# First weights at the head of both load queues, and 24 unread products on TensorE before the first pixels

**Profile.** How to read it: one execution, slowest core, us unless ns; L and a number is a source line. 1 busy time by engine, 2 the same in 40 slices (tenths; PEclk the granted TensorE clock), 3 DMA queues, 4 the chain that set the end, 5 groups by cost and what they waited for, 6 DMA issues and landing times.

```text
span 311.3 us, 7484 instructions; the slowest of 8 cores (306.2 to 311.3 us)
## 1 busy us (share of the span) xinstructions
PE 259.6 (83%) x3372; PEld 135.1 (43%) x3372; DVE 161.9 (52%) x237; ACT 122.2 (39%) x128; POOL 2.7 (1%) x10
## 2 busy tenths in 40 slices
PE   0366996999999999999999999999998966667560
PEld 0233662654654664664664765443333222212210
DVE  0351753745746755877876858754332234343431
ACT  0134343443344245145244343507756543332321
POOL 0100000000000000000000000000000000000000
PEclk9999999999999999999999999999999999999995
DMA  5999175555665673453662700005999999999995
GB/s 143 320 307 310 47 208 173 165 153 184 208 211 158 179 261 111 173 188 106 251 198 82 266 2 2 1 2 223 349 348 358 345 340 353 349 349 357 356 353 236
DMA packets 22543, 67.92 MB, mean 218 GB/s; under 512 B 1776, under 2 KB 1904, under 8 KB 18416
## 3 DMA queue, kind: packets, MB, share of 16 engines
q1 hardware_dynamic: 22016, 67.12, 64.5%
q10 hardware_dynamic: 496, 0.34, 0.4%
HBM read 33.89 MB, written 33.55 MB: 217 GB/s over the span
## 4 chain that ended last, share of the span: by engine, by line
PE 64%; DMA 22%; DVE 6%; ACT 3%; issue 2%; ACTq 1%; SPq 0%; DVEq 0%
PE gram_ps L290 23%; DMA out_steps<-out_s 19%; PE conv_ps L246 18%; PE out_ps L275 5%; PE conv_ps L267 5%; PE conv_ps L257 4%; PE conv_ps L339 3%; DMA w0T<-w_t 3%; DVE out_s L500 2%; ACT out_s L430 2%; PE out_ps L339 2%; PE inv_ps L310 1%; DVE turned L480 1%; DVE turned L491 1%; ACT r L402 1%
## 5 line engine op out<-in xcount | busy, mean ns | idle before, releaser
L290 PE MATMUL gram_ps<-turned 128*64 128x320 f32 x512 | 78.9, 438 | 3.7 <-DVE turned L480 2.4
L480 DVE STREAM_TRANSPOSE turned<-xs 128x1024 f32<-128x1024 f32 x64 | 75.3, 1217 | 4.1 <-DMA xs<-x_steps 4.1
L246 PE MATMUL conv_ps<-xs,w0T 32*64 32x256 f32 x2048 | 61.3, 386 | 14.1 <-DMA w0T<-w_t 12.7
L246 PEld LDWEIGHTS conv_ps<-xs,w0T 32*64 32x64 f32 x2048 | 47.3, 135 | 24.1 <-issue 15.0
L339 PE MATMUL conv_ps<-s_all,proj 64*128 64x512 f32 x168 | 45.2, 627 | 13.9 <-ACT out_s L430 13.7
L290 PEld LDWEIGHTS gram_ps<-turned 128*64 128x64 f32 x512 | 35.9, 137 | 38.1 <-issue 13.9
L402 ACT ACTIVATE r<-conv_ps,bn_bias,bn_scale 128x1024 f32<-128x1024 f32 x16 | 19.3, 1205 | 73.5 <-PE conv_ps L246 73.5
L430 ACT ACTIVATE out_s<-conv_ps 128x1024 f32<-128x1024 f32 x30 | 30.5, 1023 | 33.1 <-DMA out_steps<-out_s 24.6
L487 DVE TENSOR_TENSOR s_all<-r,o 128x1024 f32<-128x1024 f32 x16 | 19.5, 1221 | 34.9 <-ACT o L416 34.9
L416 ACT ACTIVATE o<-conv_ps,bn_bias,bn_scale 128x1024 f32<-128x1024 f32 x16 | 19.3, 1205 | 38.7 <-PE conv_ps L267 38.7
L491 DVE COPY turned<-out_ps 128x1024 f32<-128x1024 f32 x16 | 19.6, 1224 | 19.7 <-PE out_ps L275 19.7
(11 more groups left out here) (62 smaller groups left out, 99.0 us busy)
## 6 DMA issues: line engine op xcount, KB each, us to landing
xs<-x_steps SPq DMA_DIRECT2D x64, 512.0 KB, 7.6
out_steps<-out_s SPq DMA_DIRECT2D x32, 1024.0 KB, 7.6
w0T<-w_t ACTq DMA_DIRECT2D x4, 64.0 KB, 8.1
w<-w_t ACTq DMA_DIRECT2D x2, 32.0 KB, 7.1
vecs<-vec_cols ACTq DMA_DIRECT2D x1, 7.5 KB, 6.9
```

What stands on the lines that cost most here:

```text
L246: mm = nc.tensor.matmul(conv_ps[c * K:(c + 1) * K, i, 0:HALF], w0T[own, k, ct], xs[own, t % X_SLOTS, ct, k, c * HALF:(c + 1) * HALF], star ...
L290: mm = nc.tensor.matmul(gram_ps[c * K:(c + 1) * K, 0:GW], turned[:, t % 2, c * PER_HALF + q, C:GW], turned[:, t % 2, c * PER_HALF + q, :], ...
L480: nc.vector.transpose(turned[:, t % 2, own, 0:C].rearrange("p m (j b) -> p m j b", b=SIDE), xs[:, t % X_SLOTS].rearrange("p ct k (m a) -> ...
```

**Old kernel.**

| what | value |
|---|---|
| time, median of 3 runs | 314.28 us (312.49 to 316.11) |
| profiled execution, its own time | 313.11 us |
| span in the profile, slowest core | 311.3 us (306.2 to 311.3 over the cores) |
| PE busy | 259.6 us (83%) |
| DVE busy | 161.9 us (52%) |
| ACT busy | 122.2 us (39%) |
| chain that ended last | PE 64%, DMA 22%, DVE 6%, ACT 3% |
| granted TensorE clock, mean of a core | 0.987 to 0.991 |

**Reference program.**

```python
x: (16, 256, 128, 128) float32;  w0: (64, 256);  w1, w2: (64, 64)
residual = _bn_lrelu(_conv1x1(x, w0, b0), g0, be0, m0, v0)
out = _bn_lrelu(_conv1x1(residual, w1, b1), g1, be1, m1, v1)
out = _bn_lrelu(_conv1x1(out, w2, b2), g2, be2, m2, v2)
sub = out + residual
Vt = sub.reshape(b_, K, hw)
Vt = Vt / (L1_EPS + jnp.sum(jnp.abs(Vt), axis=2, keepdims=True))
mat = jnp.einsum('bkn,bjn->bkj', Vt, Vt)
mat_inv = jnp.linalg.inv(mat)
proj = jnp.einsum('bkj,bjn->bkn', mat_inv, Vt)
pf = jnp.einsum('bkn,bcn->bkc', proj, xf)
out = jnp.einsum('bkn,bkc->bcn', Vt, pf)
```

**Change tried.** The four loads of the first weights are split: two are issued on the sync queue ahead of the first pixels, two on the scalar queue ahead of the vectors. Between its wait for the identity and its wait for the first weights, TensorE computes 24 products of the identity with itself (64 of its columns as weights, 128 moving columns, float32) into the PSUM tile of the inverse, where nothing reads them.

```diff
+WARMING = 24
...
+        w0_rows = w0_t.rearrange("(b k) ct m -> b (k ct m)", k=SPACED)
...
+            for i in range(QUADS // 2):
+                sp.dma_start(w0T[i * SIDE:(i + 1) * SIDE].rearrange("b k ct m -> b (k ct m)"), w0_rows
+                             ).then_inc(w0_loaded, 16)
             for k in range(SPACED):
                 spaced_in(0, k).then_inc(first_loaded[k], 16)
...
             pe.wait_ge(ident_ready, 1)
+
+            for _ in range(WARMING):
+                nc.tensor.matmul(inv_ps[0:K, 0:P], ident[:, 0:K], ident[:], start=True, stop=True)
             pe.wait_ge(w0_loaded, 16 * QUADS)
...
         def _(act):
+            for i in range(QUADS // 2, QUADS):
+                act.dma_start(w0T[i * SIDE:(i + 1) * SIDE].rearrange("b k ct m -> b (k ct m)"), w0_rows
+                              ).then_inc(w0_loaded, 16)
             act.dma_start(vecs[:], vec_cols).then_inc(vecs_loaded, 16)
-            for i in range(QUADS):
-                act.dma_start(w0T[i * SIDE:(i + 1) * SIDE].rearrange("b k ct m -> b (k ct m)"),
-                              w0_t.rearrange("(b k) ct m -> b (k ct m)", k=SPACED)).then_inc(w0_loaded, 16)
             for h in range(HALVES):
                 act.dma_start(w12[h * K:(h + 1) * K], w12_t).then_inc(w12_loaded, 16)
```

**After the run.** Change in run time: +1.2%.

| | before | after |
|---|---|---|
| median of the runs beside the prediction | 315.19 us (312.49 to 321.02, 4 runs) | 319.27 us (316.67 to 321.93, 4 runs) |
| ratio | | 1.012 (95%: 1.0071 to 1.017) |
| later, beside the last experiments (chip C) | 314.99 us (20 runs) | 319.33 us (10 runs), ratio 1.0124 (1.0076 to 1.0172) |
| profiled execution: own time, span | 313.11 us, 311.3 us | 321.93 us, 320.1 us |

The change makes the kernel 1.2% slower. In some executions a few cores ran for long at a lower clock (0.81 on four cores for 160 us, from 96 or 119 us on, in the one profile that shows it), and the ratios leave such executions out. Where an experiment gives no ratio, it is compared by the mean span of all cores whose mean clock was above 0.96, over all executions, with the same mean of the kernel before, run beside it on the same chip.

A forecast was written before the change was run, and what follows sets the result against it. TensorE, waiting first for weights and then for pixels, and then the stores were taken as the chain. Up to 2.5 us gained, nearly all lost to pixel waits and delay, summed to +0.3 us: 314.5 us, range 311.8 to 317.0.

The forecast's parts named there:

- the sum: Whole kernel: net effect of earlier first layer, pixel wait and pixel delay, -0.5 to +1.5 us, likeliest +0.3 us.
- the wait for weights would go: Start of the first turn: the 12.7 us wait for weights is removed, the small loads landing in some 5 us.
- the first layer could end near 16 instead of 18.5 us: First turn: with pixels as before, the first layer ends about 0.9 us after 15.0, up to 2.5 us earlier.
- a wait for the second turn's pixels: Start of the second turn: its pixels land at about 22 us, so nearly all of the 2.5 us becomes waiting.
- two issues now stand ahead of them: Sync queue: two weight issues, 1.15 us each on the scalar queue, delay the pixels by 0 to 2.3 us, partly paid back.
- the prediction's way to the other side: Second turn: its pixels land well before 22.4 us, unmoved, so the whole 2.5 us stays, 311.8 us; over 1% faster got 0.12.

The follow-up runs named there:

- the last experiments: The change and the kernel before, each with tiny unread products making 256 instructions ahead: ratios 1.0194 and 1.0022; and the unaltered change again: 319.33 us, ratio 1.0124.

**Why the prediction was wrong.**

The forecast was no difference (314.5 us, +0.3 us in the sum); the kernel came out 1.2% slower, 319.3 us. The main cause that is shown is TensorE's clock: it fell to half while TensorE, started early, ran in short bursts between waits, mostly for pixels, and the second turn's products took 5.4 to 6.6 us instead of 3.71 us.

**What held.** It said that the wait for weights would go: the last copy landed at 3.4 to 4.1 us instead of 10.8 to 12.6 us. It said that the first layer could end near 16 instead of 18.5 us: 15.6 us on the slowest core. And it said that nearly all of this would turn into a wait for the second turn's pixels, which might come a little later, as two issues now stand ahead of them: they landed at 21.0 us in the mean of the cores instead of 20.2 us, and the second turn's products started at 21.0 us instead of 21.5 us. Up to this point the sum stood at about -0.5 us, inside the terms of the prediction. One reading was off: it took the second turn's pixels of the slowest core before to land at 22.39 us, where the weight load's wait ended. They landed at 21.83 us; the last wait there was for ScalarE, which was done at 22.27 us. So some 0.6 us lay free there between the landing and the start at 22.42 us, a small part of what the prediction's way to the other side supposed.

**The step that failed.** It took the second turn's products to run as before, 3.71 us for 128 records, and let the result at 22 us pass to the end unchanged. No term stood for TensorE's clock behind a wait, though the prediction had itself put a new wait there. In the trace of the change TensorE is ready at 9 us, computes four bursts of 1.12 us as the quarters of the pixels land, then about 1 to 2 us of the second layer, and otherwise waits until 21 us. The granted clock fell to half between 16.4 and 20.9 us on all eight cores, and the second turn's products took 5.4 to 6.6 us. So the third turn started at 33.3 us instead of 31.4 us, in the first runs of both kernels.

**That this is the cause, and not the loads or the unread products as such,** four kernels show. With the early weight loads and no unread products all eight cores lost the clock too, and the third turn started at 34.2 us. With the same loads but the first product held back to 12 us, seven of eight cores kept it, and the third turn started at 32.5 us. With the weight loads left where they were and only the 24 products added, six of eight lost it. And with the whole change and 12 more unread products in the waits of the first turn, seven of eight cores kept it, and the third turn started at 31.6 us, where the change had it at 33.1 to 33.3 us. So each half of the change alone already loses the clock on most cores. In the mean span the loads alone cost 1.8 us, the products alone 2.0 us and both 3.3 us, each against the kernel before on the same chip, with errors of about 0.5 us or more; whether the halves add up is not settled by this. The Trainium skill, in TensorE: Matmul & The Clock Gate, section "Part 1: The HAM clock gate", says that the throttled clock is the default and that activity releases it, and in "HAM oscillation" that waiting for DMA between stretches of work can throttle the clock, so that the next one starts slow. The traces agree: behind the waits of the change 128 records took 5.4 to 6.6 us on eight cores, and with these waits filled 3.71 us on seven of eight.

**The second term that was missing** comes later. TensorE's code is fetched in blocks, one about every 127 matmul records and as many weight loads, and where such a fetch falls into pixel traffic TensorE often stops, for 0.7 (the least that was counted) to 3.7 us. In the eleven profiles of this study, 155 of the some 800 fetches between 35 and 196 us that had the DMA engines over 80% busy in the 3 us ahead stood beside such a stop, and none of the some 745 that had them under 50% busy. The 96 instructions of the 24 products shift the code against the blocks: the stops were at matmul records 600, 1866 and 2499 before, and among 980, 1360, 1740, 2120 and 2753 in the five profiles with these 96 instructions and no others added, whatever work they did; with 256 ahead they were at 600, 1486, 1866 and 2499, counted without the 128 records ahead, and once at 979. Of the 32 stops of 2.3 us or more in these profiles 21 were followed by half clock, for 3.4 to 6.8 us. On the slowest core of the change the stops sum to 7.8 and 6.0 us in its two profiles, on that of the kernel before to 2.4 us; and since the slowest core is the metric, one unlucky core is enough. From the third turn to the last the change took 156.5 and 154.8 us in its two profiles, the kernel before 152.2 us.

**How the loss divides.** The mean span of the second profile of the change is 3.9 us above that of the profile before (312.4 against 308.5 us): 1.8 us stand at the start of the third turn, 2.6 us between the third and the last turn, and 0.5 us are won back behind it. The 1.8 us (1.9 us between the profiles of the first runs) are shown to come from the clock. Of the 2.6 us the stops for code make 1.1 us (3.2 us in the mean of the cores instead of 2.1), and half clock behind them, 10.2 us on two cores together, some 0.6 us, an estimate (half of it, over eight cores); the rest stays open. The two profiles of the change also differ by 1.7 us in this stretch, and the kernel before was not profiled beside the second one. Whether the stops grew because the code was shifted is only partly shown: 24 products of one column ahead of the kernel before gave 153.9 us there, 64 of them (256 instructions, no shift) 153.3 us, within what one profile can tell. In the mean span the 24 cost 2.1 us and the 64 cost 0.9 us, each against the kernel before beside it, and the 64 left the time of the slowest core where it was (1.0022, 0.9977 to 1.0066); this speaks for the shift, as far as two chips can be compared. And filling the waits gave back 1.6 us at the third turn but only some 1.1 us of the mean span, within the error, with the stops elsewhere and no shorter. So the stops can move the end by a microsecond or two when 96 instructions at the head shift the code; that the shift alone does it is not shown.

**What to carry to other kernels.**

Getting an engine ready sooner is worth nothing if the stream that feeds it comes no sooner, and for TensorE it can cost: look at what it does between the new, earlier end of its work and the next data, and price the work behind this gap at half clock (here 128 records took 5.4 to 6.6 us instead of 3.7). If it must be warmed, let the warming join up with the work (filled waits kept the clock on seven of eight cores); or let the engine start late and run through (seven of eight as well). Before you judge a change of a few instructions by a per cent, look for stops of TensorE with nothing but "issue" behind them, inside a run of products: here they moved when the code moved.

**What the runs showed of the hardware that was not expected.**

Fetching code is not free. The longest stop was 3.68 us, in a loop-free program, with a single 16 KB packet on the instruction queue beside it. The Trainium skill, in Runtime: NRT & Kernel Launch, section "Instruction fetch mechanics", says that the code is streamed in blocks of 256 instructions and that crossing into the next is mostly hidden. The block agrees with the traces (fetches about every 253 weight loads and matmuls); hidden it was in 4 of 5 cases with the DMA engines over 80% busy, and in all cases with them under 50% busy.

The clock column of the profile did not show the slow start. In the kernel before it reads 1.00 from the start, but the products of its first two turns (durations min, median, max in ns) are not all fast:

```profile
L246 PE MATMUL conv_ps<-xs,w0T x256: 374/374/684, 12.7 to 25.8; 32*64 32x256 f32 x128
```

The slow ones stand at the head, up to 16.8 us, where the first record of the clock on this core says that it rose. So the kernel before ran its first products at half clock and lost about 2 us by it, which is what the unread products were to repair, and it kept the clock afterwards. That this is because its first layer began late and ran through is what the late start of the changed kernel speaks for: started at about 12 us, it kept the clock on seven of eight cores too.
